# Last graph's work put in another order across four engines of a residual graph-layer kernel

**Trace summary.** One profiled execution on the slowest core, in us unless ns is written; L12 is line 12 of the kernel. 1 busy time (PEld: TensorE's weight loads), 2 busy tenths in 40 slices (PEclk: granted clock), 3 DMA queues, 4 the chain that ended last, 5 costly groups with the idle time before them and its releaser, 6 DMA issues.

```text
span 445.7 us, 9699 instructions
## 1 busy us (share of the span) xinstructions
PE 417.5 (94%) x3116; PEld 398.6 (89%) x3116; DVE 411.0 (92%) x1088; ACT 325.7 (73%) x704; POOL 374.8 (84%) x705
## 2 busy tenths in 40 slices
PE   0689999999999999999999999999999999999982
PEld 0668999999999999999999999999999999999971
DVE  0578899999999999999999999999999999999996
ACT  2465666887788877877888778878787788776733
POOL 2636888999998999999999999999999999987643
PEclk9989999999999999999999999999999999999997
DMA  7922222320233333212233332122333532000002
GB/s 200 233 38 63 61 59 61 67 76 26 66 79 83 83 83 83 67 48 55 78 83 83 83 83 78 45 64 61 83 83 83 93 97 57 19 24 25 27 22 94
DMA packets 62904, 32.23 MB, mean 72 GB/s; under 512 B 36512, under 2 KB 62240, under 8 KB 62880
## 3 DMA queue, kind: packets, MB, share of 16 engines
q1 hardware_dynamic: 62592, 31.67, 29.1%
q10 hardware_dynamic: 288, 0.26, 0.2%
HBM read 19.33 MB, written 8.39 MB: 62 GB/s over the span
## 4 chain that ended last, share of the span: by engine, by line
PE 81%; DVE 6%; issue 1%; POOL 1%; ACT 0%; POOLq 0%; DVEq 0%
PE ps L868 75%; PE ps L932 6%; PE ps L949 1%; DVE vlo L613 0%; DVE xb L627 0%; DVE a_pre L648 0%; DVE zlo L594 0%; DVE y L601 0%; DVE z L734 0%; DVE xdlo L655 0%; DVE z L748 0%; DVE bn_o L637 0%; DVE bn_v L624 0%; DVE bn_v L757 0%; ACT out_t L451 0%
## 5 line engine op out<-in xcount | busy, mean ns | idle before, releaser
L382 POOL TENSOR_TENSOR hwlo<-hw,hwhi 128x512 fp32r<-128x512 f32 x31 | 47.0, 1515 | 9.9 <-ACT hwhi L468 9.9
L341 POOL TENSOR_TENSOR res<-x,th 128x512 f32<-128x512 f32 x31 | 40.6, 1311 | 5.6 <-ACT th L440 5.6
L458 ACT ACTIVATE x<-y,nb_y,rs_y 128x256 f32<-128x256 f32 x60 | 32.8, 594 | 13.1 <-POOL nb_y L331 13.1
L386 POOL TENSOR_TENSOR xlo<-x_t,xhi 128x512 fp32r<-128x512 f32 x32 | 42.2, 1318 | 0.0
L868 PE MATMUL ps<-HBhi,HT 128*128 128x258 f32 x128 | 26.8, 292 | 15.0 <-POOL HBlo L361 12.5
L613 DVE TENSOR_TENSOR vlo<-ps,vhi 128x512 fp32r<-128x512 f32 x64 | 40.6, 675 | 0.0
L868 PE MATMUL ps<-W1hi,uhi 128*128 128x512 f32 x128 | 40.4, 397 | 0.0
L868 PE MATMUL ps<-W1lo,uhi 128*128 128x512 f32 x128 | 40.3, 396 | 0.0
L868 PE MATMUL ps<-Ghi,vhi 128*128 128x256 f32 x248 | 39.3, 280 | 1.1 <-DVE vlo L613 1.1
L868 PE MATMUL ps<-W1hi,ulo 128*128 128x512 f32 x128 | 40.0, 393 | 0.0
L868 PE MATMUL ps<-Glo,vhi 128*128 128x256 f32 x248 | 39.6, 282 | 0.0
(11 more groups left out here) (172 smaller groups left out, 1558.5 us busy)
## 6 DMA issues: line engine op xcount, KB each, us to landing
adj_t<-in_adj_dram SPq DMA_DIRECT2D x32, 256.0 KB, 2.7
x_t<-in_x_dram SPq DMA_DIRECT2D x32, 256.0 KB, 3.0
out_dram<-out_t SPq DMA_DIRECT2D x30, 256.0 KB, 2.4
wd_t<-in_adj_dram SPq DMA_DIRECT2D x64, 1.0 KB, 2.2
z<-in_L_gnn_W_dram SPq DMA_DIRECT2D x2, 512.0 KB, 5.4
HTb<-Hb SPq DMA_TRANSPOSE x32, 3.1
b_b<-in_L_gnn_b_dram SPq DMA_DIRECT2D x2, 256.0 KB, 5.6
x<-in_L_gnn_gamma_dram SPq DMA_DIRECT2D x1, 256.0 KB, 5.6
```

What stands on the lines that cost most here:

```text
L341: nc.gpsimd.tensor_tensor(res[:, j2], x1[:, j], th[:, j2], ALU.add).then_inc(g_res, 1)
L382: nc.gpsimd.tensor_tensor(hwlo[:, j2], hw[:, j2], hwhi[:, j2].bitcast(F32), ALU.subtract).then_inc(g_w, 1)
L386: nc.gpsimd.tensor_tensor(xlo[:, j2], x_t[:, j], xhi[:, j2].bitcast(F32), ALU.subtract).then_inc(g_x, 1)
L458: last = nc.scalar.activation(x1[:, j, c], y[:, j2, c], ACT.Identity, bias=nb_y[:, j2, c:c + 1], scale=rs_y[:, j2, c:c + 1])
```

**Starting point.**

- median of 3: 447.17 us (445.81 to 447.18)
- profiled execution's own time: 447.51 us
- its span: 445.7 us
- PE busy: 417.5 us (94%)
- DVE busy: 411.0 us (92%)
- POOL busy: 374.8 us (84%)
- ACT busy: 325.7 us (73%)
- granted TensorE clock, mean: 0.991

**Computes.**

```python
def hypergraph_conv(x, adj, W, b):          # used twice: W1 (256->512), W2 (512->256)
    H = (adj != 0); w = adj[:, 0, :]
    Dn = 1 / (H @ w); Be = 1 / H.sum(axis=1)          # 0 where not positive
    return Dn[:, :, None] * (H @ (Be[:, :, None] * (H.T @ (x @ W.T)))) + b

h = layer_norm(relu(hypergraph_conv(x, adj, W1, b1)), gamma, beta)
x = layernorm(x + hypergraph_conv(h, adj, W2, b2) + x)
norm = dinv[:, :, None] * max(adj != 0, I) * dinv[:, None, :]
x = layernorm(x + tanh(norm @ (x @ W) + b))
```

**Patch.** The sum of x and b2 of graph 31 goes from VectorE (one operation, 2x + b2) to GpSimd (two additions, in slot 30, into a buffer of its own). VectorE splits v of graph 31 before graph 30's y. Graph 30's x1 is made by ScalarE from GpSimd's scale and shift, as in the other slots, and its xd is split behind graph 31's y statistics. Graph 30's Z moves behind idle products, its A behind graph 31's Z. The residuals, output statistics and out_t of graphs 28 and 29 move back.

```diff
--- before.py
+++ after.py
@@ -151,6 +151,7 @@
         th = sb("th", [P, 2, CT, D])
         res = sb("res", [P, 2, CT, D])
         bn_o, ag_o, rs_o = sb("bn_o", [P, 2, CT, 6]), sb("ag_o", [P, 2, CT, 2]), sb("rs_o", [P, 2, CT])
+        xb_l = sb("xb_l", [P, CT, D])
         bn_l, ag_l, ve_l, rs_l = sb("bn_l", [P, CT, 6]), sb("ag_l", [P, CT, 2]), sb("ve_l", [P, CT]), sb("rs_l", [P, CT])
         ve_o, nm_o, nb_o = (sb(f"{n}_o", [P, 2, CT]) for n in ("ve", "nm", "nb"))
         out_t = sb("out_t", [P, 2, CT, D])
@@ -223,7 +224,7 @@
             sem(n) for n in ("last_agg_in_psum", "last_agg_biased", "last_tanh", "last_residual", "last_o_bn"))
         agy_last, ago_last, veo_last, rso_last, o_half, s_last = (
             sem(n) for n in ("last_y_stats", "last_o_stats", "last_o_var_eps", "last_o_rstd", "last_out", "last_stored"))
-        x1_prev, xdhi_prev, o_prev = (sem(n) for n in ("prev_x1", "prev_xd_hi", "prev_out"))
+        x2_last, xb_last, o_prev = (sem(n) for n in ("last_x_and_bias", "last_xb", "prev_out"))
 
         block = ctx.enter_context(nc.Block())
 
@@ -330,6 +331,12 @@
                 pool.wait_ge(g_ry, g + 1)
                 nc.gpsimd.tensor_tensor(nb_y[:, j2], nm_y[:, j2], rs_y[:, j2], ALU.mult).then_inc(g_nby, 1)
 
+            def sum_last_xb():
+                pool.wait_ge(s_wb, 4 * 16)
+                nc.gpsimd.tensor_tensor(xb_l[:], x_t[:, LJ], b2_b[:], ALU.add).then_inc(x2_last, 1)
+                pool.wait_ge(x2_last, 1)
+                nc.gpsimd.tensor_tensor(xb_l[:], x_t[:, LJ], xb_l[:], ALU.add).then_inc(xb_last, 1)
+
             def v_scale(g, j2):
                 pool.wait_ge(v_agv, g + 1)
                 nc.gpsimd.tensor_tensor(ve_v[:, j2], ag_v[:, j2, :, 1], eps[:], ALU.add).then_inc(g_ev, 1)
@@ -360,6 +367,8 @@
                     pool.wait_ge(g_belo, g + 1)
                     nc.gpsimd.tensor_tensor(HBlo[:, j2, :, 0:C], HT[:, j].bitcast(F32),
                                             Belo[:, j2].unsqueeze(2).to_broadcast([P, CT, C]), ALU.mult).then_inc(g_hb, 1)
+                if once_at(t, LG - 1):
+                    sum_last_xb()
                 if live(t, -1):
                     y_scale(t - 1, (k + 1) % 2)
                 if live(t, 0):
@@ -399,16 +408,13 @@
 
             run_slots(pool, slot, LG - 1)
             v_scale(LG, LJ2)
-            pool.wait_ge(v_agy, LG)
-            nc.gpsimd.tensor_tensor(ve_y[:, 1 - LJ2], ag_y[:, 1 - LJ2, :, 1], eps[:], ALU.add).then_inc(g_ey, 1)
-            pool.wait_ge(g_ey, LG)
-            nc.gpsimd.tensor_tensor(rs_y[:, 1 - LJ2], ve_y[:, 1 - LJ2], half_pow[:, 2:4], ALU.pow).then_inc(g_ry, 1)
-            residual(LG - 2, (LJ - 2) % 4, LJ2)
+            y_scale(LG - 1, 1 - LJ2)
             pool.wait_ge(ve_last, 1)
             nc.gpsimd.tensor_tensor(rs_y[:, LJ2], ve_y[:, LJ2], half_pow[:, 2:4], ALU.pow).then_inc(rs_last, 1)
+            residual(LG - 2, (LJ - 2) % 4, LJ2)
             o_scale(LG - 3, 1 - LJ2)
+            o_scale(LG - 2, LJ2)
             residual(LG - 1, (LJ - 1) % 4, 1 - LJ2)
-            o_scale(LG - 2, LJ2)
             pool.wait_ge(veo_last, 1)
             nc.gpsimd.tensor_tensor(rs_l[:], ve_l[:], half_pow[:, 2:4], ALU.pow).then_inc(rso_last, 1)
             pool.wait_ge(veo_last, 2)
@@ -520,26 +526,21 @@
                     norm_y(t, k, k % 2)
 
             run_slots(act, slot, LG - 1)
-            act.wait_ge(hw_half, 1)
-            nc.scalar.copy(hwhi[:, LJ2, 0], hw[:, LJ2, 0]).then_inc(hwhi_half, 1)
-            act.wait_ge(x1_prev, 1)
-            nc.scalar.activation(xdhi[:, 1 - LJ2, 0], x1[:, LJ - 1, 0], ACT.Copy,
-                                 scale=sc[:, LJ - 1, 2:3]).then_inc(xdhi_prev, 1)
-            act.wait_ge(hw_half, 2)
-            nc.scalar.copy(hwhi[:, LJ2, 1], hw[:, LJ2, 1]).then_inc(hwhi_half, 1)
-            act.wait_ge(x1_prev, 2)
-            nc.scalar.activation(xdhi[:, 1 - LJ2, 1], x1[:, LJ - 1, 1], ACT.Copy,
-                                 scale=sc[:, LJ - 1, 3:4]).then_inc(xdhi_prev, 1)
+            for c in range(CT):
+                act.wait_ge(hw_half, c + 1)
+                nc.scalar.copy(hwhi[:, LJ2, c], hw[:, LJ2, c]).then_inc(hwhi_half, 1)
+            norm_y(LG - 1, (LJ - 1) % 4, 1 - LJ2)
+            split_xd(LG - 1, (LJ - 1) % 4, 1 - LJ2)
             tanh_a(LG - 2, LJ2)
-            split_z(LG - 1, 1 - LJ2)
             for c in range(CT):
                 act.wait_ge(x1_half, c + 1)
                 nc.scalar.activation(xdhi[:, LJ2, c], x1[:, LJ, c], ACT.Copy,
                                      scale=sc[:, LJ, 2 + c:3 + c]).then_inc(xdhi_half, 1)
-            norm_o(LG - 3, 1 - LJ2)
+            split_z(LG - 1, 1 - LJ2)
             for d in range(DT):
                 act.wait_ge(z_half, d + 1)
                 nc.scalar.copy(zhi[:, LJ2, d], ps[:, LAST_Z_BANK[d], 0:C]).then_inc(zhi_half, 1)
+            norm_o(LG - 3, 1 - LJ2)
             tanh_a(LG - 1, 1 - LJ2)
             for c in range(CT):
                 act.wait_ge(ap_half, c + 1)
@@ -738,8 +739,6 @@
                     dve.wait_ge(a_s, g + 1)
                     nc.vector.tensor_tensor(Slo[:, j], ps[:, S_BANK[0]:S_BANK[0] + 2, 0:C], Shi[:, j].bitcast(F32),
                                             ALU.subtract).then_inc(v_s, 1)
-                if once_at(t, LG - 1):
-                    sum_xb(LG, LJ, LJ2)
                 if live(t, 1):
                     g, j, j2 = t + 1, (k + 1) % 4, (k + 1) % 2
                     dve.wait_ge(p_r0, g + 1)
@@ -760,45 +759,35 @@
             split_z(LG - 2, LJ2)
             dve.wait_ge(a_relu0, LG + 1)
             stats_v0(LG, LJ2)
-            sum_y(LG - 1, (LJ - 1) % 4, 1 - LJ2)
+            split_v(LG, LJ2, 0)
+            split_v(LG, LJ2, 1)
             dve.wait_ge(v_bnv0, LG + 1)
             dve.wait_ge(v_bnv1, LG + 1)
             aggregate_v(LG, LJ2)
-            split_v(LG, LJ2, 0)
-            split_v(LG, LJ2, 1)
+            sum_y(LG - 1, (LJ - 1) % 4, 1 - LJ2)
             stats_y(LG - 1, 1 - LJ2)
-            dve.wait_ge(v_bny, LG)
-            aggregate_y(LG - 1, 1 - LJ2)
-
             dve.wait_ge(w_half, 1)
             dve.wait_ge(g_rv, LG + 1)
             nc.vector.scalar_tensor_tensor(hw[:, LJ2, 0], ps[:, LAST_W_BANK[0], 0:D], rs_v[:, LJ2, 0:1], bW_b[:],
                                            ALU.mult, ALU.add).then_inc(hw_half, 1)
-            bias_a(LG - 2, (LJ - 2) % 4, LJ2)
+            dve.wait_ge(v_bny, LG)
+            aggregate_y(LG - 1, 1 - LJ2)
             dve.wait_ge(hwhi_half, 1)
             nc.vector.tensor_tensor(hwlo[:, LJ2, 0], hw[:, LJ2, 0], hwhi[:, LJ2, 0].bitcast(F32),
                                     ALU.subtract).then_inc(hwlo_half, 1)
-            dve.wait_ge(g_ry, LG)
-            for c in range(CT):
-                nc.vector.tensor_scalar(x1[:, LJ - 1, c], y[:, 1 - LJ2, c], ag_y[:, 1 - LJ2, c, 0:1],
-                                        rs_y[:, 1 - LJ2, c:c + 1], ALU.subtract, ALU.mult).then_inc(x1_prev, 1)
             dve.wait_ge(w_half, 2)
             nc.vector.scalar_tensor_tensor(hw[:, LJ2, 1], ps[:, LAST_W_BANK[1], 0:D], rs_v[:, LJ2, 1:2], bW_b[:],
                                            ALU.mult, ALU.add).then_inc(hw_half, 1)
-            dve.wait_ge(xdhi_prev, 1)
-            nc.vector.scalar_tensor_tensor(xdlo[:, 1 - LJ2, 0], x1[:, LJ - 1, 0], sc[:, LJ - 1, 2:3],
-                                           xdhi[:, 1 - LJ2, 0].bitcast(F32), ALU.mult, ALU.subtract)
             dve.wait_ge(hwhi_half, 2)
             nc.vector.tensor_tensor(hwlo[:, LJ2, 1], hw[:, LJ2, 1], hwhi[:, LJ2, 1].bitcast(F32),
                                     ALU.subtract).then_inc(hwlo_half, 1)
-            dve.wait_ge(xdhi_prev, 2)
-            nc.vector.scalar_tensor_tensor(xdlo[:, 1 - LJ2, 1], x1[:, LJ - 1, 1], sc[:, LJ - 1, 3:4],
-                                           xdhi[:, 1 - LJ2, 1].bitcast(F32), ALU.mult, ALU.subtract).then_inc(v_xd, 1)
-
+            bias_a(LG - 2, (LJ - 2) % 4, LJ2)
+
+            dve.wait_ge(xb_last, 1)
             for c in range(CT):
                 dve.wait_ge(y_half, c + 1)
                 nc.vector.scalar_tensor_tensor(y[:, LJ2, c], ps[:, LAST_Y_BANK[c], 0:D], Dn[:, LJ, c:c + 1],
-                                               xb[:, LJ2, c], ALU.mult, ALU.add).then_inc(yh, 1)
+                                               xb_l[:, c], ALU.mult, ALU.add).then_inc(yh, 1)
             for c in range(CT):
                 dve.wait_ge(yh, c + 1)
                 nc.vector.bn_stats(bn_y[:, LJ2, c], y[:, LJ2, c]).then_inc(bny_half, 1)
@@ -807,24 +796,25 @@
                 nc.vector.bn_aggr(ag_y[:, LJ2, c], bn_y[:, LJ2, c]).then_inc(agy_last, 1)
             dve.wait_ge(agy_last, 2)
             nc.vector.tensor_scalar(ve_y[:, LJ2], ag_y[:, LJ2, :, 1], EPS, None, ALU.add).then_inc(ve_last, 1)
-            split_z(LG - 1, 1 - LJ2)
-            stats_o(LG - 3, 1 - LJ2)
+            split_xd(LG - 1, (LJ - 1) % 4, 1 - LJ2)
 
             dve.wait_ge(rs_last, 1)
```

(14 more changed lines are left out.)

**After the run.** Run time stayed within half a per cent, up by 0.47%.

The changed kernel took 449.65 us (median of 20 runs, 447.2 to 451.12) against 447.29 us before (20 runs, 445.81 to 448.66): ratio 1.0047, 95% interval 1.0031 to 1.0063, slower by 1.4 to 2.8 us. The prediction was 446.9 us, within 445.4 to 447.8.

A forecast was written before the change was run, and what follows sets the result against it. Dependent steps of graph 31 and the engines' orders set the end; most gains are lost at ScalarE, the last tanh coming at 437.85 us against 438.03. Sum about 0.2 us less: 446.9 us, range 445.4 to 447.8.

The forecast's parts named there:

- the term for VectorE's own durations: VectorE operations in the last 30 us: no term of their own in the prediction, no change in their durations forecast.
- the rest is unchanged: Behind graph 31's last tanh, to the end of the kernel: no change forecast.
- that tanh at 437.85 us: Last tanh on ScalarE: 434.8 + 1.3 + 1.1 + 0.65 = 437.85 us, against 438.03 before.
- W: TensorE's W products in the last 30 us: about 0.3 us gained, not 1.2, having idled only 0.38 us for vlo.
- GpSimd's two additions for xb: They need about GpSimd's 2.64 us of idle time, so should delay nothing by more than some tenths.
- the direct chain's gains: Behind W: graph 31's y gains about 0.9 us, its x1 about 1.3 in all; then most is lost.

**Why the prediction was wrong.**

The forecast was no change that can be measured (about 0.2 us less); measured were 449.65 us against 447.29, 0.47% slower (0.31 to 0.63%).

**The main cause** is two stalls of VectorE behind GpSimd's additions, 1.8 us together against a gain of 0.13 us elsewhere. The new order put GpSimd's residual additions of graphs 29 and 30 where VectorE makes graph 31's x1 and then graph 31's residual sum (x1 plus tanh): the first by its place on GpSimd, behind the power for x1, the second because it waits for graph 30's tanh, which came 2.5 us later. x1 and the sum are operations from SBUF to SBUF on the chain that sets the end. x1 took 1.69 us for its two halves instead of 0.72, and the first half of the sum 1.28 us instead of 0.43. With both additions cut to 8 of 256 columns per half, and nothing else changed, the part of the kernel from graph 31's first product on fell from 32.78 to 30.99 us; before the change it was 31.12. Each alone gave 0.97 and 0.87 us. With all work kept and only graph 29's addition held back until VectorE was past x1 and xdlo, it was 31.89 us. Moving that addition behind the power for x1 in the kernel before made that kernel's last part 0.59 us longer.

**The step that failed** was the term for VectorE's own durations, put at no change without a reason: the prediction added up durations from the trace before, and said that beyond the last tanh the rest is unchanged. It put that tanh at 437.85 us, 23.27 us into the last part of the kernel (from graph 31's first product on). In the changed kernel it came at 24.27 us, since x1 stood still for 0.97 us, and the sum behind it stood still for another 0.85 us. With both additions cut it came at 23.33 us. So the sum held but for the stalls. The hint was in the rows the prediction used: the sum xb took 1.20 us in slot 30, where GpSimd's hwlo (1.30 us from 416.40) ran beside it, and 0.67 us one slot earlier (at 412.04), where GpSimd only did small operations. The size was read as the operation's cost and not as a stall. A change that reorders GpSimd's work needs that question for every VectorE operation on the chain.

The Trainium skill, "SBUF — State Buffer", "Who interferes with whom", says that VectorE shares a port pair with GpSimd, that a tensor_scalar in a two-port mode or an operation with two SBUF inputs can contend for it, and that, for the two-port modes, who comes first keeps it while the other is fully blocked. The traces here agree with the blocking: in the changed kernel GpSimd's addition ran from 428.56 to 429.84 us and x1's first half, begun at 428.62, ended at 430.00; the other addition ended at 438.62 and the sum, with two SBUF inputs, at 438.90. They agree with the other side too: VectorE's zlo, with one input in PSUM, kept 0.69 us beside a full addition. That x1, a tensor_scalar, was in a two-port mode no row shows: unstalled, its two halves took 0.72 us, as long as bn_stats of the same size (0.74).

**What held.** W was to start about 0.3 us earlier: it was 0.34. GpSimd's two additions for xb were to fit in its 2.64 us of idle time: they took 1.30 and 1.29, the next operation followed without a wait, and with the sum back on VectorE the last part was 0.05 us different. The claim that the direct chain's gains would be lost at ScalarE, which does graph 28's out_t and graph 30's tanh ahead of the last tanh, held as well: in the kernel without the stalls out_t was still on the chain and the net gain was 0.13 us, where 0.2 was forecast. So the term missing from the sum is the stalls, 1.8 us.

**Open.** The last part is 1.66 us longer in the profiled execution, but the medians differ by 2.4 us. The granted clock of the other executions says where to look. Nine of the changed kernel's 20 had a mean clock of 0.989 to 0.993 and took 447.2 to 449.4 us; the other eleven had 0.978 to 0.982 and took 449.5 to 451.1 us. None of the 46 executions of the kernel before that were timed beside the experiments was below 0.988. At 0.993 the changed kernel's median is 447.35 us, and that of the kernel before at its own highest clock (0.994 and 0.995) is 445.80 us: 1.55 us apart, about what the stalls cost. So the rest of the 2.4 us goes with a lower TensorE clock in more than half of the changed kernel's executions. Its cause is open. The change also takes 14 of 24 idle products out of TensorE's last part, whose busy time there falls from 20.6 to 18.9 us, and no run put them back. No execution below 0.988 was profiled; in the profiled ones the clock stayed at 1.00 until TensorE's last product of graph 31. The kernel with both additions cut also had three of 12 executions at 0.984, so the stalls are not needed for a lower clock, and the kernel with the sum of x and b2 back on VectorE had two of four at 0.978, beside 13 of the kernel before at 0.989 or more.

**What to carry to other kernels.**

Before long elementwise work is moved on GpSimd, write down which VectorE operations on the critical chain will run beside it, and charge those from SBUF to SBUF, other than bn_stats, up to the whole duration of GpSimd's operation. Let such GpSimd work start where VectorE reads PSUM or does bn_stats, if need be by a wait on a later VectorE step: one wait gave back 0.89 us here. When two profiled executions have equal spans but the medians differ, look at the granted clock of the start, and compare the stretch from a fixed landmark just ahead of the change. Look also at the granted clock of every execution: the profiled one may not be of the common kind.

**What the runs showed of the hardware that was not expected.**

The stall is nearly all or nothing: x1's first half, about 0.36 us before, became 1.38 us and ended 0.16 us after GpSimd's 1.28 us addition did; the first half of the sum ended 0.28 us after the other. Where the addition had a head start of 0.47 us, x1's half took 0.97 us and ended 0.15 us after it. GpSimd's addition, begun first, was not stretched in these three cases (1.26 to 1.29 us). Begun second, beside VectorE's sum of x and b2, which had started earlier, it was: 1.75 us in the kernel before, 1.29 us in the changed one, which has no such sum on VectorE.

bn_stats also reads and writes SBUF but was not held: two of them took 0.74 us from 436.34 us in the kernel before, beside GpSimd's full addition of 1.28 us from 436.51 us, and the same 0.74 us elsewhere.
